# A two-layer windowed-attention block on eight cores: who splits the first weights, who turns q, and how the first norm's vectors are spread

## The chip, the cores and the metric

One Trainium2 chip, all 8 cores, each with its own copy of the program and one image of the batch. The metric is the device time of the slowest core in microseconds, one launch, lower is better.

## The reference, cut to what matters

Each core takes one image of 16x16 tokens with 192 channels through two transformer layers of the same shape (own weights, eps 1e-5 and 1e-6). 14x14 windows are cut out of the image padded to 28x28, so that each image has four windows, three of them mostly padding.

```python
xn  = layer_norm(x, n1_w, n1_b)                 # per token, 192 channels
win = windows(pad(xn), 14)                      # 4 windows, pads are zero tokens
q, k, v = split(win @ qkv_w + qkv_b)            # 12 heads of 16
attn = softmax(q @ k.T / 4 + rel_h(q) + rel_w(q))
x   = x + unwindow(attn @ v @ proj_w + proj_b)
x   = x + gelu(layer_norm(x, n2_w, n2_b) @ fc1_w + fc1_b) @ fc2_w + fc2_b
```

`rel_h` takes q row by row of the image against 14 relative positions, `rel_w` column by column. That is why the kernel wants q in a second order, by columns.

## The kernel before, in words

The program is written by hand, one instruction stream per engine, and semaphores (`wait_ge`, `then_inc`) order the engines among each other. Each engine works its own list strictly in order, so the place of a call in the list is part of the schedule. There is no planner.

A core's 256 tokens are two tiles of 128. Products whose precision matters are made of a rounded high part and a low part: `hi` is the tensor rounded to fp32r, `lo` is what is left, and the product takes hi*hi, hi*lo and lo*hi. So weights are split before use: for the first layer's q, k and v weights ScalarE rounds (`qkv_high(i)`, i = 0, 1, 2) and GpSimd subtracts (`qkv_weights_low(i)`). For `w1`, the MLP's first weight (128 x 1536 per core), GpSimd rounds (`w1_high`); the first layer's low part is GpSimd's too (`first_w1_low`, two subtractions of 128x768, line 347), and the second layer's is VectorE's (`next_w1_low`, line 601).

One layer runs so:

1. Norm. VectorE takes mean and variance, GpSimd the reciprocal root (`root`), VectorE writes `norm_xw` = (x - mean) * weight and then `xn` = `norm_xw` * rstd + bias. In the first layer's first norm, weight and bias are spread over the partitions by TensorE (`spread_norm1`, one product of 128x384 into bank C) as soon as `row_vectors` has landed. TensorE transposes `xn`, ScalarE rounds it (`high`, `xn_hi`, line 481), VectorE takes its low part.
2. q, k, v products. VectorE adds q's bias (`q_full`), ScalarE and VectorE split q and k. SyncE's queue copies the parts into `q_stack` and `k_stack`, two operands of 128 rows that hold q, k and the relative parts together.
3. Relative products (line 870): 28 small products of `q_full` for rows, 28 of `q_cols` for columns. They need `rel_heads` and `kb_blocks` (`rel_weights`, lines 317 and 321, GpSimd). `q_cols` is q in column order (`q_by_columns`, line 361, GpSimd). Their result goes through ScalarE (`rel_hi`) and VectorE (`rel_lo`) into `q_stack`.
4. Scores by query, two heads at a time, and their row maxima on VectorE (line 702, six per layer). After every second one `tops` writes the maxima of four heads (line 712). For heads 0 to 7 GpSimd splits them (`top_parts`), for the last four VectorE does (lines 715 and 718). TensorE transposes the parts (line 923) and they go into the scores by key as their shift.
5. Scores by key, exp on ScalarE, times v (line 957). VectorE normalises in three groups (`normalise(l, g)`, lines 742 to 752). TensorE projects (lines 984 and 989).
6. Second norm, fc1, gelu, fc2.

`fill(n, bank)` is n products of zeros (128x512) whose result nobody reads; FILL_START is their number between `spread_norm1` and the first transposes. SyncE's queue carries most loads: x, then q's, k's and v's first weights, then constants; its next entries wait for q, k and the relative parts, and behind these come w1, w2 and all of the second layer's weights.

The order of GpSimd's list in the first layer is: root, low q weights, low k weights, second half of the constant rows of `k_stack`, `rel_weights`, low v weights, `q_by_columns`, constants, pads, `top_parts(0)` and `(1)`, `w1_high`, `first_w1_low`, root of the second norm.

## Time and profile before

| what | value |
|---|---|
| median of 3 runs | 110.79 us (109.42 to 111.8) |
| the profiled execution's own time | 109.39 us |
| its span, slowest core (core 1) | 107.6 us |
| spans of the eight cores | 105.8 to 107.6 us |
| busy: PE / VectorE / ScalarE / GpSimd | 96.0 / 62.1 / 41.1 / 35.4 us |
| HBM read | 5.76 MB |

The span is from the first to the last instruction of a core; the own time is what the device counted for the same execution, 1.79 us more. PE is TensorE, DVE VectorE, ACT ScalarE, POOL GpSimd, SP SyncE. Start times are from the start of the span. 14.9 us of PE's busy time are fills, so its busy share says little; the engines wait for each other in chains, and the reader has to look at which wait ends last in each stretch.

### The profile page before, as it was taken

Reading aid. Unit: us, or ns where it says so; the run is one execution under the profiler, and the core shown is the slowest. Engines: PE = TensorE matmul, PEld = TensorE weight load, DVE = VectorE, ACT = ScalarE, POOL = GpSimd, SP = SyncE. Lnnn points to the kernel's source line nnn. Section 1 sums busy time; section 2 is a strip of 40 time slices with the busy share of each in tenths; the row PEclk is TensorE's granted clock in tenths of the full one; section 3 lists DMA queues with packets and bytes.
Section 4 is the critical chain, followed back from the end, with each engine's and each line's share of the span. In section 5 each row is a group of like instructions: output and inputs, shape, how many; then the busy total and the mean of one; then the engine's idle time right before and its main releaser. Section 6 shows DMA issues by size and latency. Waiting matters only on the chain.

```text
span 107.6 us, 1909 instructions; the slowest of 8 cores (105.8 to 107.6 us)
## 1 busy us (share of the span) xinstructions
PE 96.0 (89%) x704; PEld 73.9 (69%) x704; DVE 62.1 (58%) x157; ACT 41.1 (38%) x92; POOL 35.4 (33%) x66
## 2 busy tenths in 40 slices
PE   6599699989992999989999699997999999989990
PEld 2135599757781685938995399964878766849990
DVE  2355652579997426587936645256998457663000
ACT  0709622321374256202671452312137657022411
POOL 7354994254298000029902043226320000020000
PEclk9999999999999669999999999999999999999999
DMA  2952388439999980000000006961000000000002
GB/s 46 229 171 47 101 273 239 136 87 302 201 164 197 348 308 24 0 3 0 6 0 0 0 0 209 261 182 49 0 0 0 0 6 0 0 3 0 0 0 73
DMA packets 6785, 9.86 MB, mean 92 GB/s; under 512 B 934, under 2 KB 4439, under 8 KB 6776
## 3 DMA queue, kind: packets, MB, share of 16 engines
q1 hardware_dynamic: 6342, 9.51, 32.1%
q10 hardware_dynamic: 434, 0.24, 1.4%
q8 instruction: 5, 0.08, 0.3%
q14 instruction: 4, 0.03, 0.1%
HBM read 5.76 MB, written 0.20 MB: 55 GB/s over the span
## 4 chain that ended last, share of the span: by engine, by line
issue 32%; PE 31%; DVE 13%; POOL 12%; DMA 6%; ACT 2%; SPq 1%; POOLq 1%; DVEq 0%
PE bank_cd L870 8%; DVE row_max L702 8%; PE bank_cd L1016 4%; POOL w_lo L347 3%; DMA q_stack<-rel_lo 3%; PE bank_g L801 3%; DMA row_vectors<-in_vectors 3%; PE bank_ab L801 3%; PE bank_h L807 3%; POOL w_hi L342 3%; PE bank_e L801 2%; POOL rel_heads L317 2%; PE bank_ab L815 2%; PE bank_h L801 2%; PE bank_cd L1024 2%
## 5 line engine op out<-in xcount | busy, mean ns | idle before, releaser
L807 PE MATMUL bank_h<-blank 128*128 128x512 bf16 x50 | 14.9, 423 | 1.0 <-DVE blank L754 1.0
L303 POOL TENSOR_TENSOR norm_rstd<-norm_var,minus_half 128x2 f32<-128x2 f32 x4 | 2.8, 699 | 32.2 <-DVE norm_var L622 32.2
L807 PEld LDWEIGHTS bank_h<-blank 128*128 128x128 bf16 x50 | 5.1, 105 | 6.7 <-issue 2.3
L481 ACT ACTIVATE xn_hi<-bank_ab 128x256 fp32r<-128x256 f32 x8 | 2.9, 383 | 15.8 <-PE bank_ab L815 15.7
L1016 PE MATMUL bank_cd<-w,hid 128*128 128x192 f32 x48 | 8.8, 326 | 0.0
L539 ACT ACTIVATE probs<-bank_e 128x480 f32<-128x480 f32 x10 | 5.7, 570 | 7.7 <-PE bank_e L945 7.7
L702 DVE TENSOR_REDUCE row_max<-bank_ab 128x4 f32<-128x1024 f32 x6 | 7.3, 1221 | 0.8 <-PE bank_ab L912 0.8
L1016 PEld LDWEIGHTS bank_cd<-w,hid 128*128 128x128 f32 x48 | 7.7, 190 | 0.0
L702 DVE TENSOR_REDUCE row_max<-bank_cd 128x4 f32<-128x1024 f32 x6 | 7.3, 1213 | 0.0
L667 DVE TENSOR_TENSOR rel_lo<-bank_cd,rel_hi 84x512 fp32r<-84x512 f32 x4 | 2.7, 687 | 6.6 <-ACT rel_hi L504 6.6
L941 PE MATMUL bank_e<-q_stack,k_stack 128*128 128x224 f32 (+1 forms) x20 | 5.8, 314 | 0.0
L504 ACT ACTIVATE rel_hi<-bank_cd 84x512 fp32r<-84x512 f32 x4 | 2.4, 593 | 8.8 <-PE bank_cd L870 8.8
L870 PE MATMUL bank_cd<-q_full,rel_heads 96*84 96x96 f32 (+2 forms) x56 | 4.8, 243 | 0.9 <-issue 0.9
L912 PE MATMUL bank_ab<-k_stack,q_stack 128*128 128x256 f32 x24 | 4.4, 304 | 1.3 <-DMA q_stack<-rel_lo 1.1
L945 PE MATMUL bank_e<-neg_t,sel 128*128 128x224 f32 (+1 forms) x20 | 5.5, 292 | 0.0
L870 PEld LDWEIGHTS bank_cd<-q_full,rel_heads 96*84 96x84 f32 x56 | 4.7, 153 | 1.1 <-issue 1.1
L912 PEld LDWEIGHTS bank_ab<-k_stack,q_stack 128*128 128x128 f32 x24 | 3.2, 188 | 3.3 <-issue 2.0
L941 PEld LDWEIGHTS bank_e<-q_stack,k_stack 128*128 128x128 f32 x20 | 4.0, 202 | 1.8 <-ACT probs L539 1.8
L870 PE MATMUL bank_cd<-q_cols,rel_heads 96*84 96x96 f32 (+2 forms) x56 | 4.7, 242 | 0.0
L870 PEld LDWEIGHTS bank_cd<-q_cols,rel_heads 96*84 96x84 f32 x56 | 4.7, 154 | 0.0
L539 ACT ACTIVATE probs<-bank_f 128x480 f32<-128x480 f32 x8 | 4.6, 572 | 0.3 <-PE bank_f L945 0.3
L941 PE MATMUL bank_f<-q_stack,k_stack 128*128 128x224 f32 (+1 forms) x16 | 4.5, 304 | 0.0
(209 smaller groups left out, 252.7 us busy)
## 6 DMA issues: line engine op xcount, KB each, us to landing
w_in<-in_fc_w SPq DMA_DIRECT2D x2, 768.0 KB, 7.4
qkv_in<-in_qkv_w SPq DMA_DIRECT2D x6, 192.0 KB, 7.2
w<-in_fc_w SPq DMA_DIRECT2D x2, 576.0 KB, 10.0
q_stack<-q_hi SPq DMA_DIRECT2D x4, 192.0 KB, 2.8
k_stack<-k_hi SPq DMA_DIRECT2D x4, 192.0 KB, 3.4
q_stack<-rel_hi SPq DMA_DIRECT2D x4, 168.0 KB
q_stack<-rel_lo SPq DMA_DIRECT2D x4, 168.0 KB
wp<-in_proj_w SPq DMA_DIRECT2D x2, 288.0 KB, 5.9
```

Of the source, the lines that this page charges most:

```text
L342: pool.tensor_copy(w1_hi[l][:, :, :], w1_in[l][:, :, :]).then_inc(s_w1hi, 1)
L347: pool.tensor_tensor(w1_lo[0][:, c, :], w1_in[0][:, c, :], w1_hi[0][:, c, :].bitcast(F32), ALU.subtract).then_inc(s_w1lo, 1)
L481: act.activation(xn_hi[i][:, :, tok], norm_t[a][:, 0:TOK].rearrange("p (c t) -> p c t", c=2), ACT.Copy).then_inc(n_hi[i], 1)
L539: act.activation(probs[h][:, :], key_banks[h][:, 0:NEAR + TOK], ACT.Exp).then_inc(s_ex, 1)
L702: dve.tensor_reduce(row_max[:, 2 * p:2 * p + 2, :].rearrange("p h a -> p (h a)"), pair_scores[p % 2][:, :].rearrange("p (x t) -> p x t", t ...
L801: last = pe.matmul(dst, lhs, rhs, start=(opens and i == 0), stop=(closes and i == len(pairs) - 1))
L807: pe.matmul(bank[:, :], blank[:, :], blank[:, 0:1].broadcast_to([P, 512]), start=True, stop=True)
L870: last = pe.matmul(dst[:, :, at, :], rel_heads[l][:, w, WS - 1 - i:OFFS - i, :] .rearrange("p k h -> p (k h)"), grid[:, :, at, :], start=T ...
L912: last = pe.matmul(pair_scores[p % 2][:, at:at + TOK], q_stack[0:P, h, a * P:(a + 1) * P], k_stack[0:P, h, :], start=True, stop=True)
L941: pe.matmul(dst, k_stack[0:P, h, c * P:(c + 1) * P], q_stack[0:P, h, 0:count], start=True, stop=False)
L945: last = pe.matmul(dst, sel[:, h % QUAD:h % QUAD + 1].broadcast_to([P, P]), neg_t[g][:, 0:count], start=False, stop=True)
L1016: last = pe.matmul(summed[a][:, 0:D], hid[:, m, a * P:(a + 1) * P], w2[l][:, m, :], start=False, stop=(m == MC - 1), skip_group_check=True)
```

## The change

Five edits:

- `first_w1_low` leaves GpSimd. VectorE makes the first layer's w1 low parts with `w1_low(0, g)`, one ahead of `normalise(0, 0)` and one ahead of `normalise(0, 1)`. The second layer's stay where they were.
- `q_by_columns` leaves GpSimd for ScalarE, in both layers, behind `k_high(l, 1)` and ahead of `rel_high(l, 0)`.
- `spread_norm1` is two products of 128x192, weight into bank C and bias into bank DD. VectorE starts `norm_xw` on the first and waits for the second ahead of `xn`.
- ScalarE rounds k's first weights ahead of `high(0, 0)` and v's ahead of the constant rows of `k_stack`. GpSimd subtracts q, k and v in a row, then makes `rel_weights`, and then the constant rows.
- FILL_START is 2 instead of 3.

```diff
-FILL_FIRST, FILL_START, FILL_PADS, FILL_STACK, FILL_QUERY, FILL_NORM, FILL_SPLIT = 5, 3, 1, 6, 1, 8, 1
+FILL_FIRST, FILL_START, FILL_PADS, FILL_STACK, FILL_QUERY, FILL_NORM, FILL_SPLIT = 5, 2, 1, 6, 1, 8, 1
...
-        norm1_spread = C[:, 0:2 * D].rearrange("p (v d) -> p v d", d=D)
+        norm1_spread = [bank[:, 0:D] for bank in (C, DD)]
...
-            def first_w1_low():
-                pool.wait_ge(s_w1hi, 1)
-                for c in range(2):
-                    pool.tensor_tensor(w1_lo[0][:, c, :], w1_in[0][:, c, :], w1_hi[0][:, c, :].bitcast(F32),
-                                       ALU.subtract).then_inc(s_w1lo, 1)
...
                     pool.wait_ge(n_rstd[0], 1)
-                    qkv_weights_low(0)
-                    qkv_weights_low(1)
+                    for i in range(3):
+                        qkv_weights_low(i)
+                    rel_weights(0)
                     second_k_rows()
-                    rel_weights(0)
-                    qkv_weights_low(2)
-                    q_by_columns(0)
                     make_constants()
-                else:
-                    q_by_columns(l)
...
                     w1_high(0)
-                    first_w1_low()
...
+            def q_by_columns(l):
+                act.wait_ge(s_qf, GROUPS * (l + 1))
+                act.wait_ge(s_rel, 2 * l)
+                act.activation(q_cols[:, :, :].rearrange("p g (c r) -> p g c r", r=SIDE),
+                               q_full[:, :, :].rearrange("p g (r c) -> p g c r", c=SIDE), ACT.Copy).then_inc(s_qcols, 1)
...
             qkv_high(0)
+            qkv_high(1)
             for l in range(LAYERS):
                 high(0, l)
                 if l == 0:
-                    qkv_high(1)
+                    qkv_high(2)
                     first_k_rows()
-                    qkv_high(2)
...
                 k_high(l, 1)
+                q_by_columns(l)
                 rel_high(l, 0)
...
+            def w1_low(l, c):
+
+                dve.wait_ge(s_w1hi, l + 1)
+                dve.tensor_tensor(w1_lo[l][:, c, :], w1_in[l][:, c, :], w1_hi[l][:, c, :].bitcast(F32),
+                                  ALU.subtract).then_inc(s_w1lo, 1)
...
+                if first:
+                    dve.wait_ge(s_spread, 2)
                 dve.wait_ge(n_rstd[i], l + 1)
...
                 for g in range(QUADS):
+                    if l == 0 and g < 2:
+                        w1_low(0, g)
                     normalise(l, g)
...
-                pe.matmul(norm1_spread, ones[:, :], row_vectors[0][:, R_N1W:R_PROJ, :], start=True, stop=True).then_inc(s_spread, 1)
+                for at in (R_N1W, R_N1B):
+                    pe.matmul(norm1_spread[at], ones[:, :], row_vectors[0][:, at, :], start=True, stop=True).then_inc(s_spread, 1)
```

ScalarE's list at the head of the first layer, before. `qkv_hi` is the rounded weight, one row each for q, k and v; the words in brackets are the semaphores that the instruction waits for.

```order
L471 ACTIVATE qkv_hi<-qkv_in 128x384 [waits q_weights_loaded0]
L481 ACTIVATE xn_hi<-bank_ab 128x2x128 [waits norm_transposed0] x2
L471 ACTIVATE qkv_hi<-qkv_in 128x384 [waits k_weights_loaded0]
L475 ACTIVATE k_stack<-misc 128x1536 [waits const_rows_loaded]
L471 ACTIVATE qkv_hi<-qkv_in 128x384 [waits v_weights_loaded0]
L493 ACTIVATE q_hi<-q_full 96x256 [waits q_full,q_hi_stacked]
L493 ACTIVATE q_hi<-q_full 96x256 [waits q_full]
L498 ACTIVATE k_hi<-bank_g,columns 96x256 [waits k_hi_stacked,k_product]
L498 ACTIVATE k_hi<-bank_h,columns 96x256 [waits k_hi_stacked,k_product]
L504 ACTIVATE rel_hi<-bank_cd 84x512 [waits rel_h_hi_stacked,rel_products]
```

And now:

```order
L454 ACTIVATE qkv_hi<-qkv_in 128x384 [waits q_weights_loaded0]
L454 ACTIVATE qkv_hi<-qkv_in 128x384 [waits k_weights_loaded0]
L464 ACTIVATE xn_hi<-bank_ab 128x2x128 [waits norm_transposed0] x2
L454 ACTIVATE qkv_hi<-qkv_in 128x384 [waits v_weights_loaded0]
L458 ACTIVATE k_stack<-misc 128x1536 [waits const_rows_loaded]
L476 ACTIVATE q_hi<-q_full 96x256 [waits q_full,q_hi_stacked]
L476 ACTIVATE q_hi<-q_full 96x256 [waits q_full]
L481 ACTIVATE k_hi<-bank_g,columns 96x256 [waits k_hi_stacked,k_product]
L481 ACTIVATE k_hi<-bank_h,columns 96x256 [waits k_hi_stacked,k_product]
L487 ACTIVATE q_cols<-q_full 96x512 [waits rel_products,q_full]
L493 ACTIVATE rel_hi<-bank_cd 84x512 [waits rel_h_hi_stacked,rel_products]
```

The rounding of k's weights stands ahead of both instructions on `xn_hi` and still waits for k's load; v's stands ahead of the constant rows; `q_cols` is new between `k_hi` and `rel_hi`. Line numbers are those of each program.

GpSimd's list at the same place, before and then now. `qkv_lo` is the low part of the weights, `rel_heads` and `kb_blocks` are what the relative products need.

```order
L328 TENSOR_TENSOR qkv_lo<-qkv_in,qkv_hi 128x384 [waits qkv_weights_hi,norm_rstd0]
L328 TENSOR_TENSOR qkv_lo<-qkv_in,qkv_hi 128x384 [waits qkv_weights_hi]
L333 CAST k_stack<-misc 128x1536 [waits const_rows_loaded]
L317 TENSOR_TENSOR rel_heads<-columns 96x324 [waits columns_loaded0]
L321 TENSOR_TENSOR kb_blocks<-columns 96x12
L328 TENSOR_TENSOR qkv_lo<-qkv_in,qkv_hi 128x384 [waits qkv_weights_hi]
L361 COPY q_cols<-q_full 96x512 [waits rel_products,q_full]
L306 MEMSET v_ones 128x24
```

```order
L328 TENSOR_TENSOR qkv_lo<-qkv_in,qkv_hi 128x384 [waits qkv_weights_hi,norm_rstd0]
L328 TENSOR_TENSOR qkv_lo<-qkv_in,qkv_hi 128x384 [waits qkv_weights_hi] x2
L317 TENSOR_TENSOR rel_heads<-columns 96x324 [waits columns_loaded0]
L321 TENSOR_TENSOR kb_blocks<-columns 96x12
L333 CAST k_stack<-misc 128x1536 [waits const_rows_loaded]
L306 MEMSET v_ones 128x24
```

`rel_heads` moved ahead of the cast into `k_stack` and behind the third `qkv_lo`, and `q_cols` is gone.

VectorE's list around the first layer's normalisation, before and then now. `av_t` and `rec` are the normalisation of one group of four heads, `att` its result.

```order
L731 TENSOR_TENSOR pad_sum<-pad_arg,pad_t 128x24 [waits pads_out,pad_factors]
L735 TENSOR_TENSOR pad_parts<-pad_sum,misc 128x96 [waits pad_sums]
L742 STREAM_TRANSPOSE av_t<-bank_h 128x256 [waits times_v]
L745 TENSOR_TENSOR rec<-av_t,bank_ab 128x8 [waits pad_sums_folded,times_v_turned]
L747 RECIPROCAL rec<-rec 128x8 [waits denominators]
L749 TENSOR_TENSOR av_t<-av_t,rec 128x8x16 [waits reciprocals]
L752 STREAM_TRANSPOSE att<-av_t 128x256 [waits times_v_scaled]
L742 STREAM_TRANSPOSE av_t<-bank_g 128x256 [waits times_v]
L745 TENSOR_TENSOR rec<-av_t,bank_ab 128x8 [waits pad_sums_folded,times_v_turned]
```

```order
L726 TENSOR_TENSOR pad_parts<-pad_sum,misc 128x96 [waits pad_sums]
L590 TENSOR_TENSOR w_lo<-w_in,w_hi 128x768 [waits w1_hi]
L733 STREAM_TRANSPOSE av_t<-bank_h 128x256 [waits times_v]
L736 TENSOR_TENSOR rec<-av_t,bank_ab 128x8 [waits pad_sums_folded,times_v_turned]
L738 RECIPROCAL rec<-rec 128x8 [waits denominators]
L740 TENSOR_TENSOR av_t<-av_t,rec 128x8x16 [waits reciprocals]
L743 STREAM_TRANSPOSE att<-av_t 128x256 [waits times_v_scaled]
L590 TENSOR_TENSOR w_lo<-w_in,w_hi 128x768 [waits w1_hi]
L733 STREAM_TRANSPOSE av_t<-bank_g 128x256 [waits times_v]
L736 TENSOR_TENSOR rec<-av_t,bank_ab 128x8 [waits pad_sums_folded,times_v_turned]
```

One half of `w_lo` stands ahead of each of the first two groups; the third group follows the second with nothing between.

## Rows read from the trace of the kernel before

**Rows 1.** Cores: span and mean granted clock of cores 1 and 2.

```profile
core 1: 107.6 us, clock 0.984
core 2: 105.8 us, clock 1.000
```

**Rows 2.** Timeline, VectorE, core 1, first layer (start us, us, instruction, idle before).

```profile
31.41 1.52 DVE L712 TENSOR_TENSOR top<-row_max,pad_t 128x8 f32<-128x8 f32 x1
...
33.54 1.16 DVE L718 TENSOR_TENSOR neg_top<-top,neg_top 128x8 fp32r<-128x8 f32 x1 [0.53 <-DVE neg_top L715]
```

**Rows 3.** Timeline, GpSimd, core 1, the same stretch.

```profile
29.53 1.47 POOL L342 CAST w_hi<-w_in 128x1536 fp32r<-128x1536 f32 x1
31.08 3.60 POOL L347 TENSOR_TENSOR w_lo<-w_in,w_hi 128x768 fp32r<-128x768 f32 x2
```

**Rows 4.** Timeline, VectorE, core 1, the same stage of the second layer.

```profile
82.56 0.17 DVE L712 TENSOR_TENSOR top<-row_max,pad_t 128x8 f32<-128x8 f32 x1
...
84.89 0.26 DVE L735 TENSOR_TENSOR pad_parts<-pad_sum,misc 128x96 f32<-128x96 f32 x1
...
86.98 0.17 DVE L745 TENSOR_TENSOR rec<-av_t,bank_ab 128x8 f32<-128x8 f32 x1 [0.93 <-PE bank_ab L967]
...
87.75 0.45 DVE L752 STREAM_TRANSPOSE att<-av_t 128x256 f32<-128x256 f32 x1
88.52 0.45 DVE L742 STREAM_TRANSPOSE av_t<-bank_g 128x256 f32<-128x256 f32 x1 [0.32 <-PE bank_g L957]
...
90.80 0.45 DVE L742 STREAM_TRANSPOSE av_t<-bank_f 128x256 f32<-128x256 f32 x1 [0.59 <-PE bank_f L957]
```

**Rows 5.** Timeline, TensorE, core 1: start of the projection in either layer.

```profile
43.23 0.92 PE L984 MATMUL bank_cd<-x_pb,ident 128*128 128x192 f32 x4
...
90.69 0.92 PE L984 MATMUL bank_cd<-x_pb,ident 128*128 128x192 f32 x4
```

**Rows 6.** Windows, core 1: busy us per engine, then PEclk, DMA share, GB/s.

```profile
38.00:39.00 1.00, 1.00 (x7) 0.78 (x6) 0.00 (x0) 0.57 (x1) 0.00 (x0) 0.50 1.01 343
```

**Rows 7.** Timeline, core 2: VectorE's line 712 and TensorE's line 984.

```profile
30.40 1.52 DVE L712 TENSOR_TENSOR top<-row_max,pad_t 128x8 f32<-128x8 f32 x1
...
40.73 0.92 PE L984 MATMUL bank_cd<-x_pb,ident 128*128 128x192 f32 x4
```

**Rows 8.** Tile w_lo, core 1: VectorE's own two subtractions (ns min/median/max).

```profile
L601 DVE TENSOR_TENSOR w_lo<-w_in,w_hi x2: 955/1260/1564, 52.2 to 53.7; 128x768 fp32r<-128x768 f32 x2
```

**Rows 9.** Timeline, core 1, head of the first layer, TensorE then ScalarE.

```profile
4.64 1.65 PE L1024 MATMUL bank_cd<-row_vectors,ones 128*128 128x384 f32 x2 [1.34 <-DMA row_vectors<-in_vectors]
6.08 1.49 PE L807 MATMUL bank_h<-blank 128*128 128x512 bf16 x3
...
12.93 2.40 PE L870 MATMUL bank_cd<-q_full,rel_heads 96*84 96x64 f32 x28 [0.91 <-issue]
...
8.18 0.81 ACT L481 ACTIVATE xn_hi<-bank_ab 128x256 fp32r<-128x256 f32 x2 [2.75 <-PE bank_ab L815]
```

**Rows 10.** Timeline, GpSimd, core 1, head of the first layer.

```profile
11.86 0.81 POOL L317 TENSOR_TENSOR rel_heads<-columns 96x324 f32<-96x324 f32 x1
...
12.79 0.99 POOL L328 TENSOR_TENSOR qkv_lo<-qkv_in,qkv_hi 128x384 fp32r<-128x384 f32 x1
```

**Rows 11.** SyncE's queue, core 1: issue of q, k, v weights; k's landing.

```profile
1.18 1.36 SPq L228 DMA_DIRECT2D qkv_in<-in_qkv_w  x3
...
qkv_in<-in_qkv_w SPq DMA_DIRECT2D x1, 192.0 KB, 5.4
```

**Rows 12.** Timeline, core 2: xn_hi and the first relative products.

```profile
7.04 0.71 ACT L481 ACTIVATE xn_hi<-bank_ab 128x256 fp32r<-128x256 f32 x2 [2.04 <-PE bank_ab L815]
...
11.70 2.41 PE L870 MATMUL bank_cd<-q_full,rel_heads 96*84 96x64 f32 x28 [0.85 <-issue]
```

**Rows 13.** Tile q_cols, core 1, GpSimd; and the page's group of rel_hi on ScalarE.

```profile
L361 POOL COPY q_cols<-q_full x2: 1064/1286/1508, 13.7 to 63.4; 96x512 f32<-96x512 f32 x2
...
L504 ACT ACTIVATE rel_hi<-bank_cd 84x512 fp32r<-84x512 f32 x4 | 2.4, 593 | 8.8 <-PE bank_cd L870 8.8
```

More of the change, by code:

```diff
@@ L356, in by_edge @@
                 return t[:, :, edge].rearrange("p x (c r) -> p x r c", c=EDGE)
-            def q_by_columns(l):
-                pool.wait_ge(s_qf, GROUPS * (l + 1))
-                pool.wait_ge(s_rel, 2 * l)
-                pool.tensor_copy(q_cols[:, :, :].rearrange("p g (c r) -> p g c r", r=SIDE),
-                                 q_full[:, :, :].rearrange("p g (r c) -> p g c r", c=SIDE)).then_inc(s_qcols, 1)
             def take_q_pads(l):
@@ L596, in _ @@
         def _(dve):
-            def next_w1_low():
-                dve.wait_ge(s_w1hi, 2)
-                for c in range(2):
-                    dve.tensor_tensor(w1_lo[1][:, c, :], w1_in[1][:, c, :], w1_hi[1][:, c, :].bitcast(F32),
-                                      ALU.subtract).then_inc(s_w1lo, 1)
+            def w1_low(l, c):
+                dve.wait_ge(s_w1hi, l + 1)
+                dve.tensor_tensor(w1_lo[l][:, c, :], w1_in[l][:, c, :], w1_hi[l][:, c, :].bitcast(F32),
+                                  ALU.subtract).then_inc(s_w1lo, 1)
             def next_qkv_weights_low():
@@ L612, in norm @@
                 first = i == 0 and l == 0
-                weight, bias = [norm1_spread[:, at, :] if first else vectors[l][:, 2 * (l + i - 1) + at, :] for at in range(2)]
+                weight, bias = [norm1_spread[at] if first else vectors[l][:, 2 * (l + i - 1) + at, :] for at in range(2)]
                 for a in range(TILES):
@@ L792, in _ @@
                     next_qkv_weights_low()
-                    next_w1_low()
+                    w1_low(1, 0)
+                    w1_low(1, 1)
             dve.wait_ge(s_f2, TILES * LAYERS - 1)
```

## The prediction

> **What bounds the kernel now.** I began with the cores, because the metric is the slowest of them: core 1 has 107.6 us, core 2 105.8, and core 2 alone has a mean granted clock of 1.000 [rows 1]. Both matter below, since the change does not give them the same. Next I laid the two layers beside each other in the timelines. They run the same list, so where the first takes longer than the second something disturbs it. The six row maxima agree; behind the last one they don't. VectorE's line 712 takes 1.52 us in the first layer and 0.17 in the second, and line 718 takes 1.16 us [rows 2, 4]. GpSimd's two subtractions for w1's low part last from 31.08 to 34.68, 1.80 each [rows 3]. Line 712 ends at 32.93, about when the first of them ends (32.88), and line 718 at 34.70, when the second ends. The reader is to see that these two VectorE instructions are not slow but shut out. TensorE, which needs their result for its transpose, stands still meanwhile, and afterwards core 1's granted clock is 0.50, the 1.2 GHz level, through the window 38 to 39 with PE busy all of it [rows 6].
>
> The whole stretch from line 712 to the first projection product is 43.23 - 31.41 = 11.82 us in the first layer and 90.69 - 82.56 = 8.13 in the second [rows 2, 4, 5]: 3.69 us lost on core 1. On core 2 it is 40.73 - 30.40 = 10.33 us [rows 7], so it loses 2.20: the same stall of line 712, but no low clock. The difference of 1.49 is the price of the low clock on core 1.
>
> The head of the first layer is bound by single landings and by GpSimd. On core 1 the spread product starts at 4.64, when its row lands, and TensorE later idles 0.91 us ahead of the first relative product at 12.93 [rows 9]. `rel_weights` runs from 11.86 to about 12.8, where the next subtraction starts [rows 10], so it is what ended that wait; the constant rows, cast ahead of it, made it late.
>
> **w1's low part by VectorE.** It removes 3.60 us of GpSimd and with it the stall. The stretch then runs as in the second layer: -3.69 us on core 1, -2.20 on core 2. GpSimd's rounding of w1 ends at 31.00, 0.41 ahead of line 712 [rows 2, 3], and keeps that distance, since both hang on earlier row maxima. What it adds is two subtractions on VectorE. It made two of the same shape itself at 955 and 1564 ns [rows 8]; I take 0.96, as GpSimd is quiet here, and keep GpSimd's 1.80 as the far bound. In the second layer's times, the first goes behind `pad_parts` (ends 85.15) and ends at 86.11; the transpose of 0.45 ends at 86.56, ahead of 86.98, where the next instruction waited for TensorE anyway [rows 4]. Hidden. The second goes behind `att` (ends 88.20) to 89.16. One group's normalisation takes 0.46 for its transpose and then, by group 0, 1.22 from line 745 to the end of `att` (86.98 to 88.20), so group 1 ends at 90.84, against 90.80 where group 2's transpose starts [rows 4]. Cost 0.04 us. With 1.80 each, group 0 ends at 88.63 and group 1 at 92.11: cost 1.31, all of it in front of the last projection products. I take 0.04, keep 1.31 for the range.
>
> The Trainium skill (SBUF — State Buffer, "SBUF: two separate sides") says that VectorE and GpSimd share one port pair as an exclusive lock, held for the whole instruction, against a VectorE instruction with two SBUF inputs if GpSimd's reads SBUF too. By that rule, the trace agrees, in the two ends above. It also speaks against this change: the new VectorE subtractions have two SBUF inputs and could now shut GpSimd out; but GpSimd's list holds nothing between w1's rounding and the second norm's root, so the sum stays as it is.
>
> **The constant rows behind `rel_weights`.** The wait of 0.91 us on core 1 and of 0.85 on core 2 goes [rows 9, 12], if `rel_weights` is early enough. In the new list it stands behind v's low part. On core 1: `xn_hi` from about 7.75 to 8.6, v's rounding half a microsecond, v's low part 0.99, `rel_weights` 0.94 [rows 10]: about 11.05, and TensorE gets there at 12.02 - 0.43 = 11.6. There is 0.5 us of room for a late v. The constant rows then end near 12.5, when SyncE's queue is still busy with q. I take -0.91 and -0.85; bounds 0 (it waits as before) and those.
>
> **The spread in two products, one fill less.** Weight is ready after half of 1.65, 0.82 earlier, but the transposes stand behind the fills, and three of these take 1.28 from 6.29 to 7.57 [rows 9]. One less gives 0.43, and with the norm's start 0.82 earlier `xn` isn't later than that. I take -0.43 for the transposes; bounds -0.82 and +0.4 (these products at 1.2 GHz a little longer).
>
> **k's rounding ahead of `xn_hi`.** This is the edit that can cost. ScalarE works in order, and now waits for k's weights before it may round `xn`. Their issue is the second of three in 1.36 us from 1.18, so at 1.63; they land 5.4 us later, 7.03 [rows 11]. With the rounding itself, 0.5 us, `xn_hi` can start at about 7.55. On core 1 it started at 8.18 [rows 9], so 7.75 is free: the 0.43 stands. On core 2 it started at 7.04, and that core's load has the same row, 5.4 us: now 7.55, a loss of 0.5 in place of the gain of 0.43 [rows 12]. Queued behind it are `xn_hi`, and behind that VectorE's low part and all q, k, v products.
>
> **q by columns by ScalarE.** GpSimd took 1508 and 1064 ns; ScalarE's nearest row is `rel_hi` of 84x512, 593 ns [rows 13]. It stands between `k_hi` and `rel_hi`, where ScalarE waited 8.8 us in four waits, 2.2 each [rows 13]. Taken as 0.6 and bounded by 1.5, it is covered either way, and its reader comes a whole set of 28 products (2.40 us) later. Cost nothing; without that cover, 0.6 per layer. A pad copy on GpSimd starts earlier in both layers; nobody waits for it.
>
> **The sum.** Core 1: 107.6 - 3.69 + 0.04 - 0.91 - 0.43 = 102.6. Core 2: 105.8 - 2.20 + 0.04 - 0.85 + 0.5 = 103.3. So the slowest core changes: those that start early lose part of the head gain to k's load, and the one that never had the low clock has least to win. The slowest span is 103.3, and with 109.39 - 107.6 = 1.79 around it 105.1 us, 4.3 less than the profiled execution's 109.39. That execution lies at the lower end of the runs shown; their median, 110.79, is 1.4 higher. I put half of that on top: 105.8.
>
> **The rivals.**
>
> *The low clock comes anyway.* Against it: the second layer runs the same list without it. For it: core 1's clock falls where others' don't, so it may hang on more than one idle stretch. The stall goes (2.20), the 1.49 stays on some core: 103.3 + 1.49 + 1.79 = 106.6, with the 0.7 of the median 107.3.
>
> *VectorE becomes the end of the attention stage.* The subtractions cost 1.31 us; for it, 1564 ns has been seen, against it, the second layer's were made beside a busy GpSimd: 105.8 + 1.3 = 107.1.
>
> *The stall isn't w1's.* Lines 715 and 718 run there for the first time. Then the tail stays and the head gives 0.35 on core 2: about 109.0 on the profiled scale, 109.7 on the median's. Against it: line 712 ran twice before.
>
> *Slower: the head stays at 1.2 GHz.* With one fill less, TensorE idles ahead of the q products while ScalarE waits for k's load. Three fills took 0.43 each there, which is 512 columns at 1.2 GHz, the low level [rows 9]. If that went on through both relative sets (2.40 us each at the high level), they alone cost 4.8 more: 105.8 + 4.8 = 110.6, and with the q, k, v products about 113. It decides from 5 us lost on. Against it: transposes and one more fill still lie ahead of the products.
>
> **Chances.** Forecast 0.72; low clock anyway 0.09; VectorE at the end 0.08; stall not w1's 0.05; head at 1.2 GHz 0.06, of which half ends slower. The forecast's own range is 104.1 (all cores as core 1, less some head) to 106.8 (all of the median's distance); with the first two rivals 104.0 to 108.0. A measurement of this kernel can tell about 2% from no change, here 108.6 on the median's scale. Faster by over 2%: the first three cases and the mildest of the others, 0.89. Within 2%: 0.08. Slower: 0.03.
>
> **What would show it.** In the changed kernel's profile: line 712's counterpart in the first layer at 0.17 us and granted clock 1.00 there; w_lo at 0.96 us on VectorE, twice, with group 2's transpose no later than TensorE's products; no idle time on TensorE ahead of the first relative product; ScalarE's idle time ahead of `xn_hi` now ended by k's load on most cores; the slowest core no longer core 1 by a clear margin. The forecast is wrong if the first layer's stretch from line 712's counterpart to the projection is above 8.5 us, or if `xn_hi` starts later than 8 us on most cores.

## The result and the profile after

The changed kernel takes 106.23 us in the median (105.45 to 108.03, 6 runs), the kernel before 110.23 (109.34 to 111.8, 6 runs). The ratio is 0.965 with a 95% interval of 0.958 to 0.972: faster. The profiled execution took 105.45 us. Here and below medians are over all executions of a kernel; ratios compare undisturbed ones alone, against the kernel before on the same chip.

The cores come first again (span and mean granted clock; the other four have 101.9 to 103.2 us):

```profile
core 1: 102.6 us, clock 1.000
core 2: 103.0 us, clock 1.000
core 3: 103.3 us, clock 0.983
...
core 5: 103.7 us, clock 1.000
```

The slowest core is now core 5, no longer core 1 [rows 1]. The slowest span fell by 107.6 - 103.7 = 3.9 us. On the mean of the cores it fell from 106.6 to 102.9.

**The end of the first attention stage**, core 1: timelines of VectorE, of GpSimd and of TensorE, and the window 38 to 39, in which the projection now starts:

```profile
30.20 0.17 DVE L703 TENSOR_TENSOR top<-row_max,pad_t 128x8 f32<-128x8 f32 x1
...
30.96 0.17 DVE L709 TENSOR_TENSOR neg_top<-top,neg_top 128x8 fp32r<-128x8 f32 x1 [0.52 <-DVE neg_top L706]
...
32.69 0.95 DVE L590 TENSOR_TENSOR w_lo<-w_in,w_hi 128x768 fp32r<-128x768 f32 x1
...
34.60 0.17 DVE L736 TENSOR_TENSOR rec<-av_t,bank_ab 128x8 f32<-128x8 f32 x1 [0.60 <-PE bank_ab L961]
...
35.73 0.92 DVE L590 TENSOR_TENSOR w_lo<-w_in,w_hi 128x768 fp32r<-128x768 f32 x1
...
38.41 0.45 DVE L733 STREAM_TRANSPOSE av_t<-bank_f 128x256 f32<-128x256 f32 x1 [0.16 <-PE bank_f L951]
```

```profile
28.32 1.47 POOL L342 CAST w_hi<-w_in 128x1536 fp32r<-128x1536 f32 x1
42.08 0.71 POOL L303 TENSOR_TENSOR norm_rstd<-norm_var,minus_half 128x2 f32<-128x2 f32 x1 [12.29 <-DVE norm_var L611]
```

```profile
38.30 0.92 PE L978 MATMUL bank_cd<-x_pb,ident 128*128 128x192 f32 x4
```

```profile
38.00:39.00 1.00, 1.00 (x6) 0.70 (x5) 0.81 (x3) 0.83 (x2) 0.00 (x0) 1.00 0.60 210
```

These answer to [rows 2 to 6]. Line 703 (712 before) takes 0.17 us in place of 1.52, line 709 0.17 in place of 1.16. The stretch from line 703 to the projection is 38.30 - 30.20 = 8.10 us against 11.82, and 8.10 to 8.14 on all eight cores, where it was 10.33 to 11.89. No core has a granted clock under 1.00 between line 703 and the projection. GpSimd's list is empty between the rounding and the norm's root. VectorE still idles behind the first subtraction and its transpose, 0.60 us, and ahead of group 2's transpose, 0.16, so the two subtractions are hidden.

**The head of the first layer** on core 2, ScalarE, then TensorE, then SyncE's queue:

```profile
6.97 0.52 ACT L454 ACTIVATE qkv_hi<-qkv_in 128x384 fp32r<-128x384 f32 x1 [2.15 <-DMA qkv_in<-in_qkv_w]
7.39 0.64 ACT L464 ACTIVATE xn_hi<-bank_ab 128x256 fp32r<-128x256 f32 x2
...
16.26 0.59 ACT L493 ACTIVATE rel_hi<-bank_cd 84x512 fp32r<-84x512 f32 x1 [2.23 <-PE bank_cd L864]
```

```profile
8.09 0.36 PE L795 MATMUL bank_e<-xn_hi,qkv_hi 128*96 128x256 f32 x1 [1.24 <-ACT xn_hi L464]
...
22.43 0.70 PE L906 MATMUL bank_ab<-k_stack,q_stack 128*128 128x256 f32 x4 [1.70 <-DMA q_stack<-rel_lo]
```

```profile
15.08 1.97 SPq L254 DMA_DIRECT2D q_stack<-rel_hi  x1
...
17.98 0.80 SPq L254 DMA_DIRECT2D q_stack<-rel_hi  x1
18.82 0.80 SPq L254 DMA_DIRECT2D q_stack<-rel_lo  x1
```

`xn_hi` waits for k's load, as forecast: the rounding of k's weights ahead of it starts at 6.97, when they land. The idle time ahead of the first relative product is gone, here and on every core. Yet the scores by query start at 22.43, behind 1.70 us of idle time for the last copy into `q_stack`; before they started there at 21.98. ScalarE made the second `rel_hi` by 16.85, and the queue issued it only at 17.98: it was busy without a break.

Over the eight cores the mean start of the scores is 22.17 before and 22.19 after: at the scores no gain of the head shows. To compare kernels whose first row lands at different times, I take three marks from the timelines and count them from the start of the spread product, as means over the eight cores of the one profiled execution of each kernel. The experiments of the other rows follow below.

| kernel | `xn_hi` | first relative product | scores by query |
|---|---|---|---|
| before | 3.40 | 8.07 | 18.24 |
| w1's part alone | 3.44 | 8.15 | 18.29 |
| w1's part on GpSimd in pieces | 3.50 | 8.20 | 18.49 |
| changed | 3.62 | 7.67 | 18.25 |
| the head alone | 3.44 | 7.51 | 18.00 |
| changed, three fills | 3.67 | 7.36 | 18.02 |
| changed, low parts' copies by ScalarE | 3.47 | 7.63 | 18.14 |
| changed, k's rounding behind `xn_hi` | 2.94 | 7.25 | 18.07 |
| both of these | 3.03 | 7.32 | 17.73 |
| both, three fills | 3.22 | 7.58 | 18.26 |
| both, relative weights ahead of v's low part | 2.93 | 6.82 | 17.68 |
| the same, later loads held back | 2.92 | 6.79 | 17.80 |

The first three rows have the same head, and so have `changed` and `the head alone`. Within these groups the marks differ by up to 0.18, 0.16 and 0.25 us. So a difference of 0.25 us or less between two rows is not told from scatter. By these five rows the head's edits bring the first relative product some 0.55 us forward (8.14 to 7.59 on the means), and the scores some 0.2, which is within that scatter.

### The profile page after: what moved, and what is told of

Read it like the earlier page. It is cut to its first block, busy times and chain, and to the rows that moved or that the text cites. A ratio compares the mean times of both kernels' runs of the same rounds, so it can differ in the third digit from the quotient of the medians.

```text
span 103.7 us, 1911 instructions; the slowest of 8 cores (101.9 to 103.7 us)
## 1 busy us (share of the span) xinstructions
PE 95.5 (92%) x705; PEld 75.3 (73%) x705; DVE 60.6 (58%) x159; ACT 43.1 (42%) x94; POOL 29.2 (28%) x62
## 4 chain that ended last, share of the span: by engine, by line
issue 32%; PE 31%; DVE 12%; POOL 9%; DMA 9%; ACT 2%; SPq 2%; POOLq 1%; DVEq 0%
PE bank_cd L864 9%; DVE row_max L693 8%; DMA qkv_in<-in_qkv_w 5%; PE bank_cd L1010 4%; PE bank_g L795 4%; DMA q_stack<-rel_lo 3%; PE bank_ab L795 3%; PE bank_e L795 3%; POOL w_hi L342 3%; PE bank_h L795 2%; PE bank_f L795 2%; POOL rel_heads L317 2%; PE bank_h L801 2%; DVE xn L624 2%; PE bank_ab L906 1%
## 5 line engine op out<-in xcount | busy, mean ns | idle before, releaser
L809 PEld LDWEIGHTS bank_ab<-ident,xn 128*128 128x128 f32 x16 | 2.0, 160 | 3.5 <-DVE xn L624 3.2
```

## The experiments

### w1's low part alone

```diff
-                    first_w1_low()            # GpSimd, behind w1_high(0)
+                    if l == 0 and g < 2:      # VectorE, ahead of normalise(l, g)
+                        w1_low(0, g)
```

> The kernel before with one edit: w1's low part of the first layer by VectorE in two halves ahead of the first two groups' normalisation. Theory A (all of the gain is in the tail; the head's edits cancel out over the cores): ratio to the kernel before 0.965, as the whole change; the first layer's stretch from line 712 to the projection 8.1 us on every core. Theory B (the prediction's sum, in which the head still gives 0.35 us on the core that is slowest afterwards and 1.3 on the one that was slowest before): taking 3.7 us, or 2.2 on a core without the low clock, from the spans of before leaves a slowest core of 103.9, so about 0.6 us slower than the whole change, ratio 0.970.

Measured 106.8 us in the median (105.59 to 108.49), ratio 0.9637 (0.9561 to 0.9712), as the change's 0.965. The stretch from line 712's counterpart to the projection is 8.11 to 8.14 us on all eight cores, as theory A had it. Theory B's 0.970 lies inside the interval too, so the ratio alone does not part the two.

### The head alone

The changed kernel with the two subtractions back on GpSimd.

> The changed kernel with w1's low part given back to GpSimd, so only the edits of the head and of q by columns are left. Theory A: ratio 1.000 within 0.005, and the first scores by query start no earlier than before on the mean of the eight cores (22.2 us). Theory B: 0.35 to 1.3 us faster, ratio 0.988 to 0.997. The stall of line 712 (1.5 us, then 1.2 for line 718) and the window at 1.2 GHz behind it are back under both.

111.34 us in the median (109.12 to 112.73, 12 runs), ratio 0.9997 (0.9894 to 1.010): no gain that shows, though the interval holds most of theory B's range as well. The scores start at 21.91 on the mean of the cores, against 22.17 before. The stall is back, core 1, VectorE:

```profile
29.97 1.52 DVE L710 TENSOR_TENSOR top<-row_max,pad_t 128x8 f32<-128x8 f32 x1
...
32.08 1.18 DVE L716 TENSOR_TENSOR neg_top<-top,neg_top 128x8 fp32r<-128x8 f32 x1 [0.51 <-DVE neg_top L713]
```

### The same work on GpSimd in eight pieces

```diff
                 for c in range(2):
-                    pool.tensor_tensor(w1_lo[0][:, c, :], ...)
+                    for i in range(4):
+                        part = slice(i * D, (i + 1) * D)
+                        last_piece = pool.tensor_tensor(w1_lo[0][:, c, part], ...)
```

> The kernel before with GpSimd's two subtractions of 128x768 cut into eight of 128x192, the same place and the same elements. Theory of exclusion (a VectorE instruction with two SBUF inputs waits for the end of the one GpSimd instruction that runs, and gets in between two): each of lines 712 and 718 takes at most one piece more than its 0.17 us, so at most 0.7, in place of 1.52 and 1.16; TensorE's wait behind them falls from 2.0 to 1 us or less, the low clock behind it becomes rare, ratio 0.975 to 0.985. Rival (both engines are slowed while both run, or the first use of lines 715 and 718 is what costs): lines 712 and 718 keep 1.5 and 1.2 us, ratio 1.00.

108.13 us in the median, ratio 0.985 (0.980 to 0.991). Core 1, VectorE, then GpSimd, then TensorE's transpose that needs their result, in the kernel before and here:

```profile
33.23 0.28 DVE L715 TENSOR_TENSOR top<-row_max,pad_t 128x8 f32<-128x8 f32 x1
...
34.10 0.53 DVE L721 TENSOR_TENSOR neg_top<-top,neg_top 128x8 fp32r<-128x8 f32 x1 [0.52 <-DVE neg_top L718]
```

```profile
31.78 4.52 POOL L349 TENSOR_TENSOR w_lo<-w_in,w_hi 128x192 fp32r<-128x192 f32 x8
```

```profile
34.76 0.44 PE L923 MATMUL bank_cd<-ident,neg_top 128*128 128x128 f32 x2 [2.01 <-DVE neg_top L718]
...
34.69 0.44 PE L926 MATMUL bank_cd<-ident,neg_top 128*128 128x128 f32 x2
```

This settles what the stall was. GpSimd works longer here, 4.52 us in place of 3.60, and beside the same VectorE instructions, but no single piece is over 4.52 / 8 = 0.57 us. VectorE's first instruction now waits 0.11 us and not 1.35, the second 0.36 and not 0.99. Neither wait is longer than one piece. So VectorE waits for the GpSimd instruction that is under way, to its end, and the rival, by which the two instructions would have kept 1.5 and 1.2 us, falls. TensorE's 2.01 us of idle time ahead of the transpose are gone. The stretch to the projection is 8.44 to 8.46 us on all cores, and no core shows the low clock in it, where seven had it before. The Trainium skill (SBUF — State Buffer, "SBUF: two separate sides") calls it an exclusive lock, held for the whole instruction by whoever starts first; the pieces agree.

The ratio is worse than these 0.33 us over the 8.12 of w1's part alone would make it. In the profiled execution core 1 idled 1.18 us ahead of the scores and worked them at the low level (10.36 us from their start to line 715, 8.41 on the other cores); it ended at 105.9 us, the others by 103.8. Each of the six executions has at least one core with a mean granted clock of 0.968 and a span of 105.9 us or more. Whether these lost it at the scores too is not known.

### The low parts' copies issued by ScalarE

```diff
-                sp.wait_ge(s_qlo, l + 1)
-                stack(q_stack, 2, HD, q_lo[:, :, :], s_dql)
-                sp.wait_ge(s_klo, GROUPS * (l + 1))
-                stack(k_stack, 1, HD, k_lo[:, :, :], s_dkl)
...
                 rel_high(l, 0)
+                stack_lows(l)                 # the same two copies, ScalarE's queue
                 rel_high(l, 1)
```

The edit holds for both layers.

> The changed kernel with the copies of q's and k's low parts into the stacks issued by ScalarE behind the first rel_hi in place of by SyncE. Theory Q (after the change the order of SyncE's queue is what starts the scores: on core 2 it is busy without a break from 11.1 to 19.6 us and issues the second rel_hi 1.1 us after ScalarE had made it): SyncE's queue gets 1.2 us free, the second rel_hi is issued within 0.1 us of its making, the first scores start 0.4 to 1 us earlier, ratio to the kernel before 0.957 to 0.962. Rival (the copies' own transfer time is what lasts, so that issuing earlier brings nothing; or ScalarE's issue delays the second rel_hi): the start of the scores stays at 22.2 us on the mean of the cores, ratio 0.965 or above.

106.01 us in the median, ratio 0.9653 (0.9587 to 0.9719). SyncE's queue has a gap again and issues the second `rel_hi` 0.03 us after ScalarE has made it, core 2:

```profile
14.16 0.88 SPq L254 DMA_DIRECT2D q_stack<-rel_hi  x1
15.09 1.59 SPq L254 DMA_DIRECT2D q_stack<-rel_lo  x1
16.98 0.80 SPq L254 DMA_DIRECT2D q_stack<-rel_hi  x1
```

The last two copies are issued 1.0 us earlier on core 2 and the last one 0.45 earlier on the mean of the cores, three of which worked their q and k products at the low level here. The scores start 0.1 earlier on the mean (18.14 for 18.25), which is scatter. Theory Q had the queue right, but the rival had the start of the scores (22.07) and the ratio: the queue was full, and it wasn't the only thing that held the scores.

### k's rounding behind `xn_hi` again

```diff
             qkv_high(0)
-            qkv_high(1)
             for l in range(LAYERS):
                 high(0, l)
                 if l == 0:
+                    qkv_high(1)
                     qkv_high(2)
```

> The changed kernel with one part of it undone: ScalarE rounds k's weights behind its copy xn_hi again, as the kernel before does; nothing else differs. Theory A (in the changed kernel xn_hi waits for k's load): xn_hi starts between 6.8 and 7.2 us on every core instead of 7.0 to 7.76, TensorE idles less than 0.6 us ahead of the q products, fewer cores work the q and k products at the low clock (0.41 us for a 128x256 product instead of 0.28), and the first relative product starts near 10.7 to 11.2 on most cores. Of that little reaches the scores by query, since they wait for the copies of q's and k's low parts, which SyncE's queue issues: 21.6 to 22.3 against 21.65 to 22.94, so ratio to the kernel before 0.960 to 0.965. Rival B (the low clock in the head comes from one fill fewer, not from the wait for k's load): some cores still start the first relative product past 12.3, ratio as the changed kernel's, 0.965. Rival C (k rounded later makes the k products wait): TensorE idles ahead of the k products by 0.3 to 0.7 us and the ratio rises to 0.967 to 0.970.

107.67 us in the median (105.44 to 109.69); there is no ratio for it. The profile answers for the head: `xn_hi` comes 0.68 us earlier (2.94 for 3.62), no core starts the first relative product past 11.63, which speaks against rival B, and in front of that product 0.27 to 0.48 us of idle time are back on seven cores. I put these to GpSimd, whose low parts of k and v now start behind k's late rounding; the run with the relative weights moved, below, bears it out. Of 0.68 us, 0.42 reach the first relative product and 0.18, within scatter, the scores.

### Three fills in place of two

> The changed kernel with three fills ahead of the transposes instead of two, as before; k's weights still rounded ahead of xn_hi. Theory A (TensorE's low clock on single cores in the head comes from waiting for xn_hi behind k's load): nothing changes, since the third fill of 0.2 to 0.43 us lies beside that wait; xn_hi as in the changed kernel where k's load lands late (7.4 to 7.8), ratio 0.963 to 0.967. Rival B (the missing fill is what lets the clock fall): no core works the q and k products at 0.41 us for 128x256, the first relative product starts by 11.7 on all cores, ratio 0.955 to 0.962. Rival C (the fill delays the transposes and everything behind): xn_hi 0.4 later on all cores, ratio 0.968 to 0.970.

107.85 us in the median, ratio 0.9746 (0.9643 to 0.985), so not told from the changed kernel. `xn_hi` stays where it was (3.67 for 3.62), since it waits for k. In the profiled execution no core worked more than 5 of its 20 q and k products at the low level, against 13 and 19 on cores 3 and 5 of the changed kernel. One execution is too few to say that the fill did it.

### Both repairs of the head, with two and with three fills

> The changed kernel with k's weights rounded behind xn_hi, and the copies of q's and k's low parts issued by ScalarE behind its first relative rounding instead of by SyncE. Theory A (the head's gain was lost at two places, the wait for k's load and SyncE's queue): with both gone the scores by query start 0.6 to 1.0 us earlier than in the changed kernel on the mean of the cores, near 21.2 to 21.6 where that was 22.19, and the ratio to the kernel before is 0.955 to 0.960. Rival B (what ends last ahead of the scores is something else, the transfers' own time or the second relative set): the mean stays at 22.0 or later and the ratio at 0.963 to 0.966.

106.22 us in the median (105.05 to 107.47), ratio 0.9638 (0.9601 to 0.9674). The scores start at 17.73 for 18.25, and the slowest span is 103.6. Theory A had the places right and the size too large: 0.5 us (0.3 against the head alone), and the ratio lies in rival B's range, not in its own.

> As the kernel with k's weights behind xn_hi and the low parts' copies on ScalarE, and three fills ahead of the transposes instead of two. Theory A (one fill less gives 0.43 us where nothing else holds xn_hi): xn_hi starts 0.2 to 0.43 us later than with two, near 7.3, and the scores by query as much later; ratio 0.002 to 0.004 above that kernel's. Rival B (the fill keeps the clock up): the scores by query start earlier or as early, no core works the q and k products at 0.41 us for 128x256, and the ratio is the same or 0.003 to 0.01 lower.

105.87 us in the median, ratio 0.9676 (0.9641 to 0.971). `xn_hi` comes 0.19 later and the scores 0.53 later; the ratio is 0.004 above, at theory A's end, with intervals that overlap. With k's rounding ahead, the third fill had gone with scores 0.23 earlier, so what it does to the scores stays open.

### The relative weights between k's and v's low parts

The kernel with both repairs and two fills, and this besides:

```diff
-                    for i in range(3):
+                    for i in range(2):
                         qkv_weights_low(i)
                     rel_weights(0)
+                    qkv_weights_low(2)
                     second_k_rows()
```

> The kernel with k's weights rounded behind xn_hi and the low parts copied by ScalarE's queue, and GpSimd's relative weights between the low parts of k and of v instead of behind both. Theory A (the idle time of 0.18 to 0.48 us ahead of the first relative product came back there because GpSimd's three low parts ran 1.1 us later): the idle time is gone on all cores, the scores by query start 0.2 to 0.5 us earlier, mean 21.2 to 21.4 where that kernel had 21.62, and the ratio to the kernel before is 0.958 to 0.962. Rival B (the landing of the last copy into q_stack, 3.2 to 4.7 us after its issue, sets the scores, whatever is ahead of it): the products start earlier, and the scores by query stay at a mean of 21.6 with more idle time ahead; ratio 0.963 to 0.965.

108.32 us in the median, ratio 0.976 (0.966 to 0.986), above both ranges. The first relative product starts 0.5 us earlier (6.82), with no idle time, and the scores start where they did (17.68 for 17.73). That is rival B's mechanism. The idle time moved to the front of the scores, 0.33 to 2.35 us; on core 0, where it was 2.35, the scores ran at the low clock, and that core ended at 105.7 us.

### The later loads held back

The kernel just above, and this besides:

```diff
                 if l == 0:
+                    sp.wait_ge(s_drl[1], 16)
                     load_back(0)
```

> As the kernel before it in this call, and the loads of the later weights (w1, w2, the norm vectors, layer 2) wait until the last copy into q_stack has landed. Theory A (these 1.3 MB, issued within 2 us behind it, share the 16 DMA engines with it and lengthen it): it lands 2.0 to 2.8 us after its issue instead of 3.2 to 4.7, the scores by query start 0.5 to 1.0 us earlier on the mean, ratio 0.952 to 0.958; w1 still lands by 28.5, in time for GpSimd's rounding. Rival B (the copy's own time, or what was issued ahead of it, sets its landing): no core changes by over 0.3 us, ratio as without the wait. Rival C (the delayed loads come late somewhere behind, at GpSimd's rounding of w1 or in layer 2): ratio above 0.966, and the wait shows there.

106.85 us in the median, ratio 0.969 (0.961 to 0.977), not told from the kernel just above. The scores start at 17.80: rival B again. GpSimd's rounding of w1 waits for nothing on any core, so rival C's wait isn't there. But with no other load behind, the windows show the copies by themselves, core 6 (the last two numbers are the DMA engines' share and GB/s), and SyncE's queue:

```profile
19.00:20.00 1.00, 1.00 (x7) 0.54 (x6) 0.61 (x4) 0.22 (x1) 0.18 (x1) 1.00 0.91 250
20.00:20.50 0.50, 0.50 (x3) 0.10 (x1) 0.17 (x1) 0.30 (x1) 0.36 (x2) 1.00 0.24 78
20.50:21.00 0.50, 0.12 (x1) 0.00 (x0) 0.44 (x3) 0.18 (x1) 0.16 (x2) 1.00 0.00 0
```

```profile
17.62 0.80 SPq L254 DMA_DIRECT2D q_stack<-rel_lo  x1
21.16 0.35 SPq L239 DMA_DIRECT2D w_in<-in_fc_w  x1
```

Ten copies of 168 or 192 KB, some 1.8 MB, keep the 16 DMA engines busy (share 0.91 in the row from 19 to 20) until some point between 20.0 and 20.5, and their landing lets SyncE's queue go at 21.16: 0.66 to 1.16 us behind the last packet. The Trainium skill (DMA: Bandwidth & Descriptors, "Anatomy of one DMA — SWDGE (gpsimd) path") puts most of the fixed 2.0 us of a transfer that GpSimd issues behind its last byte. These transfers are SyncE's, and for them the trace has 0.66 to 1.16.

### q by columns on GpSimd, ahead of and behind k's second rows

```diff
                     rel_weights(0)
+                    q_by_columns(0)           # GpSimd; ScalarE's call is gone
                     second_k_rows()
```

> The changed kernel with q by columns back on GpSimd, between its relative weights and the second rows of k; nothing else differs. Theory A (ScalarE's 1.10 us for it are hidden under the first relative product, and GpSimd's are too): q's low part on VectorE is 1.2 to 1.6 us again instead of 0.68, all of it hidden; ratio 0.963 to 0.967, no difference. Rival B (VectorE held by GpSimd's copy delays q's and k's low parts, and with them SyncE's queue): the issue of the low parts' copies comes 0.5 us later, the scores by query up to 0.5 later, ratio 0.968 to 0.970. Rival C (ScalarE free 1.1 us earlier helps the first relative rounding): ratio 0.955 to 0.961.

110.05 us in the median, ratio 0.997 (0.992 to 1.003): the whole gain of the change is gone. None of the three theories foresaw the size. Core 3, GpSimd, SyncE's queue, TensorE, and the windows:

```profile
11.06 1.06 POOL L355 COPY q_cols<-q_full 96x512 f32<-96x512 f32 x1 [0.32 <-DVE q_full L641]
12.07 1.46 POOL L333 CAST k_stack<-misc 128x1536 fp32r<-128x1536 f32 x1
```

```profile
11.47 1.30 SPq L254 DMA_DIRECT2D q_stack<-q_hi  x2
13.60 1.19 SPq L254 DMA_DIRECT2D k_stack<-k_hi  x2
...
20.28 0.80 SPq L254 DMA_DIRECT2D q_stack<-rel_lo  x1
```

```profile
23.64 1.19 PE L908 MATMUL bank_ab<-k_stack,q_stack 128*128 128x256 f32 x4 [2.56 <-DMA q_stack<-rel_lo]
```

```profile
25.00:30.00 5.00, 5.00 (x22) 4.40 (x21) 3.74 (x5) 0.38 (x2) 0.39 (x2) 0.50 0.87 199
```

k's second rows end 1.1 us later, at 13.53, and SyncE's queue waits for them before k's high part: it is done with q at 12.8 and goes on at 13.60. Everything behind it in the queue comes later. From the mark the scores start at 18.97, 0.7 us later than in the changed kernel. TensorE idles 2.11 to 2.56 us ahead of them on seven cores, and on those seven the granted clock from 24 to 31 us is 0.50 to 0.62; from the start of the scores to the last maximum they take 10.2 to 11.6 us in place of 8.4. On core 7 it idled 0.44 us, and the clock stayed at 1.00.

> As the kernel with q by columns on GpSimd, but behind the second rows of k instead of ahead of them, so that these are ready 1.1 us earlier; q by columns then ends near 13.0, ahead of the second relative product at 14. It collides with VectorE's q_lo as before. Theory A (what cost 4 us there was that SyncE's queue waited for k's rows until 13.5 and issued the relative copies 1.5 to 2 us later, so that TensorE idled 2.1 to 2.6 us ahead of the scores and worked them at the low clock): SyncE issues k's high part by 12.9, the last copy by 18.9, TensorE idles under 1.7 us, 0 or 1 core shows the low clock from 24 to 31, ratio 0.962 to 0.970. Rival B (GpSimd's copy beside q_lo is what costs, by VectorE's longer q_lo of 1.2 to 1.8 us): the last copy is issued past 19.5 still, most cores at the low clock in the scores, ratio above 0.985.

With the two calls exchanged, 107.98 us in the median (106.66 to 110.78), ratio 0.983 (0.971 to 0.996). The last copy is issued by 19.39 on all cores (theory A had 18.9; the three past it worked their q and k products at the low level), TensorE idles 0.16 to 1.45 us, every core's clock from 24 to 31 is 1.00, the slowest span is 104.6. That is theory A's mechanism, with a ratio above its range. The three cores do not explain the ratio: with the low parts' copies on ScalarE it was 0.965 with three such cores. VectorE's `q_lo` and GpSimd's copy still collide, core 1, where VectorE is first, and core 3, where GpSimd is:

```profile
11.62 0.68 DVE L648 SCALAR_TENSOR_TENSOR q_lo<-q_full,q_hi 96x512 fp32r<-96x512 f32 x1
...
11.69 1.52 POOL L355 COPY q_cols<-q_full 96x512 f32<-96x512 f32 x1
```

```profile
12.28 1.05 POOL L355 COPY q_cols<-q_full 96x512 f32<-96x512 f32 x1
...
12.34 1.53 DVE L648 SCALAR_TENSOR_TENSOR q_lo<-q_full,q_hi 96x512 fp32r<-96x512 f32 x1
```

Whoever comes second waits: 1.52 or 1.53 in place of 1.05 or 0.68. What this costs is not shown: the ratio is 0.018 above the changed kernel's, with intervals that just touch.

No version beats the changed kernel by more than the intervals.

## Why the prediction was right, and where not

**w1's low part.** Right, term by term. Forecast -3.69 on core 1, measured 8.10 - 11.82 = -3.72; core 2 -2.20, measured 8.13 - 10.33 = -2.20. The subtractions took 0.95 and 0.92 us, taken as 0.96, and cost nothing. The low clock in this stretch went with the stall, so the first rival fell. The eight pieces show the cause, and this part alone gives the whole gain within the intervals.

**The relative weights.** The wait of 0.91 us on core 1 and 0.85 on core 2 is gone as forecast, and the product starts 0.40 us earlier from its mark. But no more than some 0.2 us of it, within scatter, reached the scores, and this is the step that failed. I ended the head's account at the first relative product and said of the constant rows only that SyncE's queue was still busy with q then. I did not ask what is late next: the copies into the stacks, by the queue that issues them and by the DMA engines that carry 1.8 MB. So of the terms -0.91, -0.85 and -0.43 nothing shows at the scores beyond scatter.

**One fill less, and k's rounding.** `xn_hi` waits for k's load on seven cores and on core 4 for the transposes. The forecast of it was close: 7.75 on core 1 and 7.55 on core 2, measured 7.70 and 7.39. On the mean of the cores from the mark it is 0.22 us later than before, and 0.04 in the kernel with the head alone. By the experiment the order costs 0.68 us at `xn_hi` (0.50 against the head alone), so it ate the fill's gain; at the scores it was worth 0.18, or about 0.4 with ScalarE issuing the low parts' copies.

**q by columns.** Mis-sized: 1.10 us for 0.6, inside the bound of 1.5, and hidden, so the sum was not touched. Its place mattered in a way I hadn't seen: ahead of k's second rows GpSimd's list has no room for it.

**The sum.** Core 1: 102.6 forecast and measured. Core 2: 103.3 forecast, 103.0 measured. Both agree in part by chance. On core 1 the scores start 23.00 - 21.77 = 1.23 us earlier, near the 1.34 of the sum, but its row for the spread product landed at 3.73 and not at 4.64; counted from there the scores gain 0.32. How much of these 0.91 us is luck stays open: core 4 of the changed kernel has its row at 4.70 and starts `xn_hi` at 7.67, as core 1 does at 7.70, and the scores at 22.25. On core 2 the scores began 0.45 later where I had 0.35 earlier, and the second layer's head was 1.0 shorter: its idle time ahead of the scores was 1.43 us before and 0.45 after. That is one core's scatter, since on the mean of the cores the way from the first layer's projection to the second layer's scores is 30.90 us before and 30.75 after. The forecast of the time, 105.8 for 106.23, rests on the tail. The slowest core is now core 5, which the head did not help: its scores start at 22.94, and at 22.54 before.

**The rival of the head at 1.2 GHz** happened in part. Core 5, TensorE, and core 3's window (granted clock 0.66):

```profile
8.44 0.53 PE L795 MATMUL bank_e<-xn_hi,qkv_hi 128*96 128x256 f32 x1 [0.63 <-ACT xn_hi L464]
8.77 0.41 PE L795 MATMUL bank_e<-xn_hi,qkv_lo 128*96 128x256 f32 x1
...
12.91 2.37 PE L864 MATMUL bank_cd<-q_full,rel_heads 96*84 96x64 f32 x28
```

```profile
8.00:13.00 5.00, 4.47 (x26) 4.13 (x27) 2.17 (x7) 3.51 (x8) 5.00 (x11) 0.66 0.29 72
```

A product takes 0.41 us on core 5, as on core 3, where core 2 has 0.28. From the first q product to the first relative one it is 12.91 - 8.44 = 4.47 us, on core 2 11.04 - 8.09 = 2.95: 1.5 us lost, on the two cores that ended last. It ended with the q and k products and did not go on through the relative sets (2.37 us, the high level), so it cost 1.5 and not 4.8.

The runs say more of when it happens. Five kernels round k ahead of `xn_hi` with two fills: the changed one, the head alone, the one with ScalarE's copies and the two with q by columns on GpSimd. In their profiled executions 11 of 40 cores worked 13 or more of their 20 q and k products at 0.40 us or longer. Four kernels round k behind it, with two fills: there it was never more than 9 of 20, on 32 cores. So this low clock goes with the wait for k's load.

What stays open: whether a third fill beside that wait keeps the clock up (no core of 8 fell in its one execution), and what idle time ahead of the scores lets it fall. In the first layer 1.16, 1.18, 1.49 and 1.67 us were followed by the low level on single cores of four kernels, 1.68, 1.70 and 1.75 on single cores of three others were not; between 2.11 and 2.56 us it was eight cores of nine, and the ninth, with 2.37 (core 4 of the head alone), stayed up.

## What to carry to other kernels

A VectorE instruction of 0.17 us with two SBUF inputs can wait for a whole GpSimd instruction beside it: cut the GpSimd work in pieces, or move it to where its neighbour has idle time. When a wait goes, follow the work to the next place where all of it must have arrived, here the last copy ahead of the scores, and count the queue and the bytes there before booking the gain. Compare cores from a mark behind the first landing, or luck is booked as gain.

## What was not expected of the hardware

- The issue of a copy of 168 or 192 KB mostly holds SyncE's queue for 0.56 to 0.88 us, and now and then for up to 2.41 (core 0 with w1's part alone). Ten in a row fill it for 8 us.
- ScalarE's copy of 96x512 from SBUF with a strided read took 1.10 us, and a rounding of 84x512 from PSUM 0.59.
- The granted clock's row can read 1.00 while the durations are those of the low level (core 5: 0.41 us for 128x256, granted 1.00 from 8 to 13). Here the durations are the better witness.
- The scores at the low clock cost 2 to 3 us on a core: from their start to line 703's counterpart it is 8.4 us at full clock, 10.35 on core 0 of the kernel with the relative weights moved and 11.5 on core 3 with q by columns ahead of k's rows.
